# Layer 0's attention as a software pipeline, its output product moved into the merge, and the recurrence's exit interleaved with the experts

### Which function is being tuned?

```python
xn = layernorm(x)
s = linear_attention(xn)            # layer 0; phi(z) = elu(z) + 1, 16 heads of 8
g = silu(moe_top1(xn))              # 8 experts, each 128 -> 512 -> 128
x = x + s * g
xn = layernorm(x)
s = recurrence(xn)                  # layer 1; decayed states, group norm, gate, w_o
g = silu(moe_top2(xn))
x = x + s * g

def linear_attention(xn):           # sums over a sequence of 256 tokens, by head
    Q, K, V = xn @ Wq, xn @ Wk, xn @ Wv
    num = phi(Q) @ (phi(K).T @ V)
    den = phi(Q) @ sum(phi(K)) + 1e-6
    return (num / den) @ Wo
```

### What does the change do?

In layer 0's attention the product with `Wo` is taken out; the divided output stays in `S`. Keys and queries get separate steps and semaphores, the key map becomes one instruction with ScalarE's `Relu` beside its `Exp`, the queries' projection alternates between two PSUM banks, and the order of work inside a group is altered on every engine. In the merge TensorE turns `S`, ScalarE copies it, TensorE multiplies it by `Wo`, and VectorE reads the product from PSUM; the first three pairs are copied out to `S` ahead, and the order of ScalarE's and TensorE's work in a pair changes. At the recurrence's exit barrier 3 is gone, the last group's steps stand between those of the first expert tiles, and the rows' loads are issued ahead of the weights'.

```diff
...
+            def turn_out(i):
+
+                pe.wait_ge(AT.ot_kept, i)
+                for j in range(PT):
+                    last = pe.transpose(PS[:, 2 + j // GT, j % GT * P:(j % GT + 1) * P], S[:, i * PT + j, :], IDENT[:])
+                last.then_inc(AT.o_turned, 1)
+
+            def out_weights(i):
+
+                pe.wait_ge(AT.ot_kept, i + 1)
+                if i <= M_AHEAD:
+                    pe.wait_ge(s_ahead, i)
+                else:
+                    pe.wait_ge(CB[0].post_steps, i)
+                for j in range(PT):
+                    last = pe.matmul(M_S[:, j, :], M_OT[i % 2][:, j, :], WA[:, 3, :], start=True, stop=True)
+                last.then_inc(AT.s_made, 1)
+
             def turn(i):
                 pe.wait_ge(s.xn_made, i + 1)
-                if i >= 2:
-                    pe.wait_ge(s.xt_made, i - 1)
+                pe.wait_ge(s.xt_made, i)
                 for j in range(PT):
...
                 last.then_inc(s.logits_made, 1)
-            turn(0)
-            for i in range(1, PAIRS):
-                turn(i)
-                logits(i - 1)
+            turn_out(0)
+            for i in range(M_AHEAD + 1):
+                turn_out(i + 1)
+                out_weights(i)
+            for i in range(PAIRS):
+                if i >= M_AHEAD and i + 1 < PAIRS:
+                    out_weights(i + 1)
+                if i >= 1:
+                    turn(i - 1)
+                if 1 <= i < PAIRS - M_AHEAD - 1:
+                    turn_out(i + M_AHEAD + 1)
+                if i >= 2:
+                    logits(i - 2)
+            turn(PAIRS - 1)
+            logits(PAIRS - 2)
             logits(PAIRS - 1)
...
             def project(g):
                 xt = A_XT[g % LEAD]
                 pe.wait_ge(AT.xt_made, g + 1)
-                pe.wait_ge(AT.phi_made, g)
                 pe.wait_ge(AT.v_made, g)
                 for j in range(GT):
-                    pe.matmul(PS[:, 2 + j // 2, (j % 2) * 2 * D:(j % 2 + 1) * 2 * D], xt[:, j, :],
-                              WA[:, 1:3, :].rearrange("p a d -> p (a d)"), start=True, stop=True)
-                pe.matmul(PS[:, 1, :], WA[:, 0, :], xt.rearrange("p a b -> p (a b)"),
-                          start=True, stop=True).then_inc(AT.qkv_made, 1)
+                    last = pe.matmul(PS[:, 2 + j // 2, (j % 2) * 2 * D:(j % 2 + 1) * 2 * D], xt[:, j, :],
+                                     WA[:, 1:3, :].rearrange("p a d -> p (a d)"), start=True, stop=True)
+                last.then_inc(AT.kv_made, 1)
+                if g >= 2:
+                    pe.wait_ge(AT.phi_made, g - 1)
+                pe.matmul(PS[:, Q_BANKS[g % 2], :], WA[:, 0, :], xt.rearrange("p a b -> p (a b)"),
+                          start=True, stop=True).then_inc(AT.q_made, 1)
             def sums(g, par):
...
-
             def body(g):
                 par = g % 2
-                if g + 1 < G:
-                    project(g + 1)
                 if g == 0:
                     pe.wait_ge(N0.lg_kept, LEAD)
                 sums(g, par)
-                if g > 0:
-                    turn_back(g - 1)
                 if g + LEAD < G:
                     turn(g + LEAD)
                 if g == G - 3:
                     totals()
+                if g + 1 < G:
+                    project(g + 1)
                 apply(g, par)
-                if g > 0:
-                    final(g - 1)
                 if g + LEAD < G:
                     logits(g + LEAD)
...
             turn(1, 1, 0)
+            if la:
+                pe.wait_ge(RW.s_kept, CREDIT + G - 1)
             hidden(0, 0, 0)
-            tile_rounds(pe, 1, n - 1, body)
+            if la:
+                last_turn()
+                turn(2, 2, 0)
+                hidden(1, 1, 0)
+                last_final()
+                result(0, 0, 0)
+            tile_rounds(pe, 1 + la, n - 1, body)
             hidden(n - 1, (n - 1) % WB, (n - 1) // WB)
             for t in (n - 2, n - 1):
...
+
+            def keep_out(i):
+                act.wait_ge(AT.o_turned, i + 1)
+                if i >= 2:
+                    act.wait_ge(AT.s_made, i - 1)
+                nc.scalar.activation(M_OT[i % 2].rearrange("p (b a) c -> p b (a c)", b=2), PS[:, 2:4, :], ACT.Copy
+                                     ).then_inc(AT.ot_kept, 1)
+            for i in range(M_AHEAD + 1):
+                keep_out(i)
             root(0)
             for i in range(1, PAIRS):
                 apply(i - 1)
+                root(i)
+                if i + M_AHEAD < PAIRS:
+                    keep_out(i + M_AHEAD)
                 if i >= 2:
                     keep(i - 2)
-                root(i)
             apply(PAIRS - 1)
             keep(PAIRS - 2)
...
-            def exps(g, par):
-                act.wait_ge(AT.qkv_made, g + 1)
+            def keys(g, par):
+                act.wait_ge(AT.kv_made, g + 1)
+                act.wait_ge(AT.phik_made, g)
                 kv = PS[:, 2:4, :].rearrange("p b (j c d) -> p (b j) c d", c=2, d=D)
-                nc.scalar.activation(A_E, kv[:, :, 0, :], ACT.Exp).then_inc(AT.ek_made, 1)
+                nc.scalar.activation(A_E, kv[:, :, 0, :], ACT.Exp)
+                nc.scalar.activation(A_R, kv[:, :, 0, :], ACT.Relu).then_inc(AT.rk_made, 1)
                 nc.scalar.activation(A_VA[par][:, :, 0:D], kv[:, :, 1, :], ACT.Copy).then_inc(AT.v_made, 1)
-                nc.scalar.activation(A_E2.rearrange("p a b -> p (a b)"), PS[:, 1, :], ACT.Exp
+
+            def queries(g, par):
+                act.wait_ge(AT.q_made, g + 1)
+                act.wait_ge(AT.phi_made, g)
...
                 hidden(t, q)
                 silu(t - 1, (q - 1) % WB)
             if la:
-                tile_rounds(act, 0, TILES[la], lambda t, q, use: hidden(t, q))
+                hidden(0, 0)
+                last_affine()
+                hidden(1, 1)
+                last_keep()
+                tile_rounds(act, 2, TILES[la], lambda t, q, use: hidden(t, q))
...
+            def ahead(i):
+                v.wait_ge(AT.s_made, i + 1)
+                v.tensor_copy(pair(S, i), M_S).then_inc(s_ahead, 1)
+
             def gate(i):
                 v.wait_ge(got[i % YB], 16 * (i // YB + 1))
-                v.tensor_tensor(M_Y[i], M_Y[i], pair(S, i), ALU.mult).then_inc(b.post_steps, 1)
+                if i < M_AHEAD:
+                    v.wait_ge(s_ahead, i + 1)
+                else:
+                    v.wait_ge(AT.s_made, i + 1)
+                v.tensor_tensor(M_Y[i % YM], M_Y[i % YM], pair(S, i) if i < M_AHEAD else M_S, ALU.mult
+                                ).then_inc(b.post_steps, 1)
             def add(i):
                 v.wait_ge(b.post_steps, i + 1)
-                v.tensor_tensor(pair(X, i), M_Y[i], pair(X, i), ALU.add).then_inc(b.x_made, 1)
...
-            kp, ko = Steps(AT.phi_steps, 2), Steps(AT.out_steps, 2)
+            ko = Steps(AT.out_steps, 2)
             stats, variances, scales, choose, count, slots, begins, tiles = dve_norm(v)
-            def phi(g, par):
-
-                kp.at(g)
-                kv = PS[:, 2:4, :].rearrange("p b (j c d) -> p (b j) c d", c=2, d=D)
-                v.wait_ge(AT.ek_made, g + 1)
-                v.tensor_scalar(A_E, A_E, 1.0, None, ALU.min).then_inc(AT.phi_steps, kp.one())
+            def phi_keys(g, par):
+                v.wait_ge(AT.rk_made, g + 1)
+                v.scalar_tensor_tensor(out=A_KF[par], in0=A_E, scalar=1.0, in1=A_R, op0=ALU.min, op1=ALU.add
+                                       ).then_inc(AT.phik_made, 1)
+
+            def phi_queries(g, par):
                 v.wait_ge(AT.eq_made, g + 1)
-                v.tensor_scalar(A_E2, A_E2, 1.0, None, ALU.min).then_inc(AT.phi_steps, kp.one())
...
                         scales(b)
+                if g > 0:
+                    divide(g - 1)
                 mask(g)
-                if g + 1 < G:
-                    phi(g + 1, (g + 1) % 2)
+                phi_queries(g, g % 2)
...
                         last.then_inc(N0.ln_steps, 1)
                         variances(batch_of(i))
+                if g + 1 < G:
+                    phi_keys(g + 1, (g + 1) % 2)
                 if 8 <= g < 12:
                     for h in range(4 * (g - 8), 4 * (g - 7)):
...
-            chosen = [inputs(t, t, 0) for t in range(2)]
+            if la:
+                hold(v, tiles_made, 1)
+                chosen = [inputs(0, 0, 0)]
+                last_normalize()
+                chosen.append(inputs(1, 1, 0))
+                last_gate()
+            else:
+                chosen = [inputs(t, t, 0) for t in range(2)]
             for t in range(2):
...
             sp.wait_ge(RW.chunk_steps, 4 * (G - 1))
-            sp.wait_ge(tiles_made, 1)
-            arrive(sp)
-            for t in range(2):
-                first_weights(sp, 1, t)
             for s in (SC.sent0, SC.sent1):
                 sp.wait_ge(s, G // 2 * 16 * GT * CHOICES[1])
```

(143 more changed lines are left out.)

26 lines of the change are left out of this document (7 added, 19 removed).

### What does the profiler show before the change?

How to read it: one execution, slowest core, us unless ns; L and a number is a source line. 1 busy time by engine, 2 the same in 40 slices (tenths; PEclk the granted TensorE clock), 3 DMA queues, 4 the chain that set the end, 5 groups by cost and what they waited for, 6 DMA issues and landing times.

```text
span 1004.5 us, 20656 instructions
## 1 busy us (share of the span) xinstructions
PE 865.9 (86%) x5592; PEld 787.5 (78%) x5592; DVE 674.8 (67%) x1791; ACT 494.9 (49%) x1115; POOL 526.4 (52%) x516
## 2 busy tenths in 40 slices
PE   5998995999996397899999999978999999999900
PEld 4878884989996396788888888867899999999900
DVE  7767784445553878899999999993444444444456
ACT  5568643767774472144444443533344443443456
POOL 2336462445555001488888888752454554454545
PEclk9989997999999556899999999997999999999955
DMA  7921015677773401011111111117767776776578
GB/s 196 400 90 41 25 62 149 198 203 204 215 214 91 165 1 43 20 48 52 48 53 48 50 48 40 38 38 208 207 201 213 216 207 211 211 211 201 147 214 298
DMA packets 153080, 138.68 MB, mean 138 GB/s; under 512 B 14382, under 2 KB 125708, under 8 KB 151756
## 3 DMA queue, kind: packets, MB, share of 16 engines
q1 hardware_dynamic: 139852, 110.94, 37.0%
q0 software_dynamic: 13184, 27.22, 7.9%
HBM read 90.80 MB, written 43.11 MB: 133 GB/s over the span
## 4 chain that ended last, share of the span: by engine, by line
PE 57%; DVE 18%; issue 8%; ACT 6%; DMA 5%; POOL 3%; SPq 1%; DVEq 1%; POOLq 0%; ACTq 0%; PEldq 0%
PE PS L655 18%; PE PS L665 18%; PE PS L705 5%; PE PS L726 3%; DVE ARENA L1595 3%; DMA ybuf<-ARENA,DST 2%; PE PS L557 2%; PE PS L646 2%; POOL disp L458 2%; DMA ARENA<-ybuf 2%; DVE XN L1636 2%; PE PS L727 2%; ACT XN_ROWS L797 2%; DVE B L1611 1%; DVE WA L1657 1%
## 5 line engine op out<-in xcount | busy, mean ns | idle before, releaser
L404 POOL DMA_INDIRECT ybuf<-ARENA,DST x220 | 211.3, 960 | 241.5 <-DVE ARENA L1520 128.7
L934 ACT ACTIVATE ARENA<-PS,ARENA 128x256 f32<-128x256 f32 x440 | 172.2, 474 | 168.7 <-PE PS L655 141.1
L665 PEld LDWEIGHTS PS<-XN,ARENA 128*128 128x128 f32 x1760 | 213.7, 192 | 5.6
L655 PE MATMUL PS<-ARENA,XN 128*128 128x256 f32 x880 | 213.3, 386 | 4.5 <-DVE ARENA L1492 1.8
L665 PE MATMUL PS<-XN,ARENA 128*128 128x128 f32 x1760 | 214.2, 275 | 0.0
L655 PEld LDWEIGHTS PS<-ARENA,XN 128*128 128x128 f32 x880 | 161.7, 194 | 24.4 <-issue 4.9
L726 PE MATMUL PS<-XN,TOEP 128*128 128x256 f32 x512 | 153.4, 381 | 1.5 <-POOL XN L1843 1.5
L1852 POOL DMA_INDIRECT disp<-XN_ROWS,POS x128 | 128.5, 1004 | 38.5 <-issue 38.5
L1843 POOL TENSOR_TENSOR XN<-ARENA 128x1024 f32<-128x1024 f32 x48 | 92.2, 1950 | 87.8 <-ACT ARENA L1003 87.1
L727 PEld LDWEIGHTS PS<-XN,TOEP 128*128 128x128 f32 x512 | 97.5, 190 | 13.0
L458 POOL DMA_INDIRECT disp<-XN_ROWS,POS x64 | 63.6, 994 | 83.0 <-DVE POS L1182 66.1
(11 more groups left out here) (231 smaller groups left out, 1377.5 us busy)
## 6 DMA issues: line engine op xcount, KB each, us to landing
XN<-in_L_ffn_w SPq DMA_DIRECT2D x142, 256.0 KB
XN<-in_L_ffn_W SPq DMA_DIRECT2D x78, 256.0 KB
ARENA<-disp SPq DMA_DIRECT2D x110, 130.0 KB, 2.5
disp<-XN SPq DMA_DIRECT2D x10, 1040.0 KB, 16.1
ARENA<-ybuf SPq DMA_DIRECT2D x32, 256.0 KB, 4.7
X<-in_L_attn_x SPq DMA_DIRECT2D x16, 256.0 KB, 4.0
ARENA<-ybuf SPq DMA_DIRECT2D x8, 512.0 KB, 5.1
ARENA<-XN_ROWS SPq DMA_DIRECT2D x16, 256.0 KB, 2.7
```

Of the source, the lines that this page charges most:

```text
L404: pool.indirect_dma_start(out=ybuf, out_offset=bass.IndirectOffsetOnAxis(ap=DST[:, q, h:h + 1], axis=0), in_=F_Y[q % 2][:, h, :], in_offse ...
L655: last = pe.matmul(PS[:, 2 + 2 * par + c // 2, (c % 2) * SLOT:(c % 2 + 1) * SLOT], F_W1[q][:, c * P:(c + 1) * P], F_X[par], start=True, st ...
L665: last = pe.matmul(PS[:, 6 + par, h * D:(h + 1) * D], F_H[par][:, c, h * P:(h + 1) * P], F_W2[q][:, c, :], start=(c == 0), stop=(c == FC - 1))
L934: last = nc.scalar.activation(F_H[par][:, c, :], PS[:, 2 + 2 * par + c // 2, (c % 2) * SLOT:(c % 2 + 1) * SLOT], func, bias=F_PAR[par][:, ...
```

### How fast was the old version?

| | before |
|---|---|
| median of three runs | 1002.49 us |
| the profiled execution's own time / its span | 1006.24 us / 1004.5 us |
| TensorE busy | 865.9 us, 86% of the span |
| VectorE busy | 674.8 us, 67% |
| ScalarE busy | 494.9 us, 49% |
| GpSimd busy | 526.4 us, 52% |
| chain that ended last, share of TensorE / VectorE | 57% / 18% |

### What did the forecast say?

The largest stretch, layer 0's attention, was taken as bound by the loop from projection through exponentials, feature maps and mask, no engine saturated. 1002.5 - 16 (attention) - 1 (merge) - 4 (exit) gives about 982 us, range 966 to 999.

### What happened to the run time?

New time over old: 1.0111, so slower.

The changed kernel takes 1016.20 us (median of four runs, 1012.49 to 1019.01) against 1002.58 us for the kernel before (four runs): the ratio is 1.0111 with a 95% interval of 1.0080 to 1.0142. It is slower by about 1.1%, where 982 us was predicted. The profiled execution took 1019.01 us, its span 1017.3 us.

A forecast was written before the change was run, and what follows sets the result against it.

The forecast's parts named there:

- The merge, predicted to save 1 us: Merge after layer 0's experts: receives the output product, pairs now every 5.63 us; all its effects sum to about 1 us saved.
- the late first gate: Start of the merge: the first gate was to start 2 us late.
- the halved last logits: End of the merge: the last logits, 6.64 us for two pairs, were to be halved.
- most likely the added products keep the clock up: Merge, now at half clock: the added TensorE work, doubled per pair, most likely keeps the clock up.
- a pair takes about 6 us: Merge: with the clock kept up, a pair takes about 6 us; pairs followed one another every 5.63 us before.
- the copies overlap VectorE's part: Merge: ScalarE gets another copy, but the square root moves ahead of it, so its copies run beside VectorE's work.
- The sum of TensorE's work: Merge: TensorE's work per pair doubles to 5.4 us at full clock: product twice 0.89, logits as much, each turn half.
- strongest way to the other side: Merge stays at half clock: TensorE over 10 us a pair, some 35 us more, about 1017 us; any slower time 0.10.
- The attention, predicted to save 16 us: Layer 0's attention: groups at about 7 us, not 8 to 9; ten groups times 1.6 us off the experts' start.
- The exit, predicted to save 4 us: Recurrence's exit: loading rows first and overlapping the last group with the first tiles saves 4 us.

### Why was the prediction wrong?

**The main cause.** The kernel took 1016.20 us, 1.1% more than before, where 982 us was predicted. It is slower because the output product that left layer 0's attention made the merge (from the last expert product of layer 0 to the recurrence's first turn) 24.2 us longer, 95.0 us instead of 70.8. That is more than the 13.7 us by which the merge begins earlier; the recurrence's exit and what follows it add 2.4. With that product left out of the merge, the merge took 73.4 us and the kernel 992.35 us, 1.1% less than before.

**The merge, predicted to save 1 us.** The sum did not come out by its own terms: eight pairs (of eight token tiles each) at 6 instead of 5.63 us cost 3, the late first gate 2, and the halved last logits give back 3.3, which is nearly 2 us lost. Three steps of it failed by more. The first is "most likely the added products keep the clock up". The merge begins at the full clock of the experts, but after the products computed ahead TensorE idles 8.7 us until the first normalized pair; the granted clock goes from 1.00 to 0.50, the lower of its two levels. It reads 1.00 again from about 334 to 338 us, while TensorE waits a second time, for 3.5 us, and then 0.50 from 340 to 370 us, with TensorE at its four steps (turns of a normalized and of an output pair, logits, product with `Wo`) for 10.5 us of a pair's 12.65. With both gaps filled by products nobody needs, the clock read 1.00 until 350 us, a pair took 7.7 us instead of 12.2 to 12.7, and the kernel 1003.8 us, a ratio of 1.0015 to the kernel before instead of 1.0111. The halving of the last logits, which was to come from the same clock, failed with it: two pairs' logits took 6.64 us, as before. The Trainium skill's page "TensorE: Matmul & The Clock Gate", section "HAM oscillation — how this bites in real kernels", warns of just such idle gaps between bursts; by that rule the first turn here starts at the lower clock, and the trace agrees (1.97 us at 0.50, where the filled gap gave 1.04 at 1.00).

The second is "a pair takes about 6 us" at the full clock, with "the copies overlap VectorE's part". They do, but TensorE waits for them: ScalarE's copy of a turned output waits for a product with `Wo`, the copy of the turned normalized pair stands behind it in ScalarE's order, and TensorE's next turn, with one pair of banks where there had been two, waits for that copy. The work of both engines adds up: 5.5 + 1.95 us of a measured 7.69 at full clock, 10.5 + 1.95 of 12.65 at half. The sum of TensorE's work was right (5.4 predicted, 5.5 measured), though its 0.89 us for eight passes is a row of the chain and not eight times the mean 278 ns, since passes overlap; that it would run beside ScalarE was not looked up in the order of waits. With only ScalarE's two copies swapped, the kernel took 1004.95 us (ratio 1.0006); with the gaps filled and the logits made 64 columns wide as well, so that the clock held for most of the merge, 5.84 us a pair and 996.4 us. The two parts together give back about 17 us of the 24 (ratios 1.0111 and 0.9937).

The third is "the first gate starts 2 us late". VectorE's first product of the merge starts 14.1 us after the last expert product instead of 9.6, 4.5 us late, because VectorE first makes the three copies of the product to `S` (311.18, 314.61 and 318.04 us) and each copy waits for its product. No run took this back and kept the product; with all else mended it was still 4.3 us late, most of the 6.7 us that the merge then lacked (77.5 us against 70.8).

The prediction named the half clock as its strongest way to the other side, over 10 us a pair and 1017 us. Its mechanism came, as one of several; that its time agrees with the measured 1016.2 is in part luck. It made the merge 34 us longer where 24.2 were measured, and left the other stages 20 us shorter where they gained 11.3. It was given far too small a chance, 0.10 for any slower time: the trace before already showed the clock at 0.50 from 325 to 395 us, TensorE busy or not, and the step that was to lift it, work that waits for two other engines, was the least certain of the sum.

**The attention, predicted to save 16 us** by groups of 7 instead of 8 to 9 us, **saved 11.3** to the first expert product (168.45 to 157.14 us), and the experts 2.4 more. The mechanism held, the size was off: steady groups did take 6.2 to 6.8 us (a division's last step starts at 98.60, 104.79 and 111.55 us), but towards the end VectorE waited 3.2 us for a mask that GpSimd cuts between its dispatches, TensorE ran dry (3.15 of 6 us busy from 118 to 124 us), its clock went to 0.50 from 124 to 130 us, and the groups there took 7 to 9.4 us (the same step at 120.97, 128.06 and 136.49 us). The last dispatch of rows, which was to set the gain, did come 13.9 us sooner (144.2 instead of 158.1 us); behind it the chain now goes through VectorE's last division and its counts of tiles. All this is read from the two traces; no run tested it.

**The exit, predicted to save 4 us** by loading rows first and letting the recurrence's last group overlap the first tiles, **cost about 1.** From the recurrence's first turn to layer 1's first expert product it saved 5.0 us, about as forecast: the rows' load came 6.9 us sooner, and TensorE then waited 4.3 us for the weights behind it. But the third tile can't be prepared before layer 1's output biases have landed, and that load still stands behind eight weight loads: VectorE has them 300.4 us after the recurrence's first turn, and had them 300.6 us after it before. The 5 us were swallowed there; TensorE waited 2.2 us, ran the third tile's first products at a granted clock of 0.55 (3.43 us instead of 1.89 at 1.00), and the fourth tile started 308.1 us after the recurrence's first turn instead of 306.9. With the biases' load put ahead of the weights this distance was 303.8 us, 3.1 less than before, and the kernel took 1011.07 us, a ratio of 1.0071 whose interval overlaps the changed kernel's. How much of the 4 to 5 us in the whole time is the biases' was not isolated, since that execution's merge was 3.6 us shorter too.

### What carries over to other kernels?

When work moves into a stage, write down for each engine which step of another engine releases its next step, and add the times round the ring; summing each engine's work by itself finds only the best case. Ask also what TensorE does just before: here two idle stretches were followed by 30 us in which a pair cost TensorE 10.5 us instead of 5.5. An in-order engine that serves two consumers should serve the one on the ring first: that swap of two of ScalarE's copies was worth about 10 us here (ratios 1.0111 and 1.0006).

### What was not expected of the hardware?

Work added to TensorE made the kernel faster: sixteen products of 512 columns that nobody reads, put into two idle gaps of the merge, took its ratio to the kernel before from 1.0111 to 1.0015, about 10 us. And being busy was not the same as getting the clock: at the end of the merge before the change TensorE was busy for the whole of 375 to 380 us, with 8-column logits for most of it, and the granted clock read 0.50 throughout:

```profile
375.00:380.00 5.00, 5.00 (x26) 5.00 (x25) 2.00 (x5) 3.49 (x8) 0.00 (x0) 0.50 0.00 0
```

(us, TensorE busy, weight loads, VectorE, ScalarE, GpSimd, granted clock, DMA share, GB/s). After the change it read 1.00 from 335 to 337 us, while TensorE stood idle. What of TensorE's work brings the clock up was not settled by these runs.
